# Gelu squares written token by token, and all calls in a new order

### What does this kernel compute?

```python
def _L1_attn_ref(inputs, keys, vals):
    scores = jnp.einsum('bld,sd->bls', inputs, keys)
    g = jax.nn.gelu(scores, approximate=False)
    l2 = jnp.linalg.norm(g, axis=-1, keepdims=True)
    w = g / l2 * jnp.sqrt(512)
    return jnp.einsum('bls,sv->blv', w, vals)

x = _layernorm(x + _L0_attn_ref(x, ...))   # 16 heads, rotary, squared causal scores
x = _layernorm(x + _L0_ffn_ref(x, ...))    # both operands rounded to FP4 in blocks of 16
x = _layernorm(x + _L1_attn_ref(x, ...))   # above
x = _layernorm(x + _L1_ffn_ref(x, ...))    # 128 -> 512 -> 128, gelu
```

### What was edited?

For units 4 to 8 ScalarE writes the square of chunk c and token t at position 4t + c, and no longer at 256c + t, so that the four values that VectorE adds stand side by side. The order of the calls on all engines, the table of PSUM banks, the order in which stages take over the banks, and the places and lengths of the holds (20 matmuls before, 26 after) are new. No other operation differs.

```diff
+        def by_token(u):
+
+            return g_sq[:, 0:NC * wide(u) * P].rearrange("p (t c) -> p t c", c=NC)
...
             def square_g(u):
...
-                act_op(chunks_of(g_sq[:, :], u), chunks_of(g[u % 2][:, :], u), ACT.Square,
-                       scale=1.0 if u < SUMS_FROM else NS ** -0.5).then_inc(s["square_g"], 1)
+                squares = chunks_of(g_sq[:, :], u) if u < SUMS_FROM else by_token(u).rearrange("p t c -> p c t")
+                act_op(squares, chunks_of(g[u % 2][:, :], u), ACT.Square, scale=1.0 if u < SUMS_FROM else NS ** -0.5)\
+                    .then_inc(s["square_g"], 1)
...
             def chunk_sums(u):
                 dve.wait_ge(s["square_g"], u + 1)
                 wait(dve, "turn_sums", u - 1)
-                dve.tensor_reduce(g_sum[:, 0:wide(u) * P], chunks_of(g_sq[:, :], u).rearrange("p c t -> p t c"), AX.X, ALU.add)\
+                dve.tensor_reduce(g_sum[:, 0:wide(u) * P], by_token(u), AX.X, ALU.add)\
                    .then_inc(s["chunk_sums"], 1)
```

The start of TensorE's list, as an example of the new order:

```diff
             project(0)
             project(1)
-            hold("transpose_qk", 0, 8)
+            hold("transpose_qk", 0, 6)
             transpose_qk(0)
+            hold("scores0a", 0, 7)
+            scores0(0)
             project(2)
-            hold("scores0a", 0, 1)
-            scores0(0)
-            hold("scores1b", 0, 4)
             scores1(0)
             transpose_qk(1)
+            add_state(0)
             centre_values(0)
-            hold("centre_w2", 0, 1)
+            transpose_rq(0)
+            hold("scores0a", 1, 5)
+            scores0(1)
             project(3)
-            centre_w2(0)
-            add_state(0)
-            transpose_rq(0)
+            hold("z_state", 0, 3)
+            scores1(1)
+            z_pattern(0)
```

More of the change, by code:

```diff
@@ L49 @@
 BANK = {
-    "project": (1, 5, 1, 1, 6, 5, 5, 5),
-    "transpose_qk": (7, 7, 6, 3, 5, 3, 7, 5),
[4 rows of a table removed]
[L56 to L80, removed]
+    "project": (5, 1, 1, 1, 5, 1, 3, 3),
+    "transpose_qk": (7, 7, 1, 7, 7, 5, 1, 7),
[4 rows of a table added]
+    "centre_values": (2,),
+    "transpose_rq": (1, 4, 3, 4, 6, 3, 7, 6),
+    "z_state": (7, 7, 2, 7, 7, 4, 3, 6),
+    "transpose_feats": (1, 3, 5, 5, 3, 1, 1, 6),
+    "transpose_last": (1, 2, 4, 5, 2, 3, 3, 7),
+    "output_projection": (7, 7, 2, 7, 4, 7, 3, 6, 4),
+    "turn_state": (3, 4, 1, 7, 3, 3, 6),
+    "centre_w2": (7,),
+    "turn_gate_up": (3,),
+    "transpose_xq": (7, 4, 6, 7, 4, 7, 1, 7, 3),
+    "gate": (3, 3, 1, 5, 4, 6, 3, 3, 3),
+    "up": (1, 1, 5, 1, 3, 3, 1, 1, 5),
+    "turn_down": (7,),
+    "transpose_h": (5, 1, 5, 1, 1, 5, 3, 1, 1),
+    "mlp_down": (6, 1, 3, 6, 7, 6, 4, 1, 3),
+    "transpose_x2": (6, 4, 6, 4, 6, 6, 6, 5, 7),
+    "key_scores_b": (6, 4, 5, 4, 6, 1, 1, 7, 3),
+    "key_scores_a": (7, 4, 6, 2, 5, 1, 7, 5, 4),
+    "sum_squares": (4, 2, 4, 1),
+    "weigh_values": (7, 4, 5, 7, 5, 7, 3, 5, 2),
+    "turn_sums": (3, 7, 1, 1, 6, 1, 4, 4, 5),
+    "transpose_x3": (7, 1, 3, 6, 4, 6, 7, 7, 7),
+    "ffn_up_a": (7, 5, 3, 2, 1, 4, 4, 1, 7),
+    "ffn_up_b": (5, 2, 2, 5, 7, 3, 1, 5, 5),
+    "ffn_down": (3, 7, 6, 2, 6, 7, 6, 6, 7),
 }
@@ L752, in _ @@
             output_projection(0)
+            transpose_rq(1)
             turn_state(0)
             project(4)
-            transpose_feats(1)
-            transpose_rq(1)
+            centre_w2(0)
             scores0(2)
             z_state(1)
+            scores1(2)
             turn_state(1)
             z_pattern(1)
-            scores1(2)
+            hold("transpose_last", 2, 2)
             output_projection(1)
+            transpose_feats(2)
+            transpose_last(2)
             transpose_rq(2)
+            transpose_qk(3)
@@ L779, in _ @@
+            transpose_feats(3)
             z_state(2)
             scores1(3)
-            transpose_rq(3)
             z_pattern(2)
-            transpose_feats(3)
+            turn_state(2)
+            transpose_xq(1)
+            output_projection(2)
+            gate(1)
             turn_down(0)
-            output_projection(2)
-            transpose_xq(1)
-            gate(1)
+            transpose_last(3)
+            up(1)
             transpose_h(0)
-            up(1)
+            z_state(3)
@@ L806, in _ @@
-            transpose_feats(4)
-            mlp_down(1)
+            transpose_feats(4)
+            output_projection(3)
+            add_state(4)
+            key_scores_b(0)
+            transpose_h(1)
+            key_scores_a(0)
+            transpose_rq(4)
+            transpose_last(4)
+            mlp_down(1)
+            turn_state(3)
             transpose_xq(2)
             project(7)
-            transpose_last(5)
             gate(2)
-            z_state(4)
             up(2)
             sum_squares(0)
+            transpose_last(5)
@@ L815, in _ @@
+            z_state(4)
             transpose_x2(1)
+            scores0(5)
+            key_scores_b(1)
             turn_state(4)
             z_pattern(4)
-            scores0(5)
+            transpose_qk(6)
+            key_scores_a(1)
+            scores1(5)
             weigh_values_a(0)
-            key_scores_a(1)
-            key_scores_b(1)
-            scores1(5)
+            add_state(5)
+            output_projection(4)
+            weigh_values_b(0)
             turn_sums(0)
-            weigh_values_b(0)
+            sum_squares(1)
@@ L854, in _ @@
             ffn_down_b(0)
+            output_projection(5)
             transpose_xq(4)
             key_scores_a(2)
-            transpose_feats(6)
             transpose_h(3)
             gate(4)
+            mlp_down(3)
+            transpose_feats(6)
             up(4)
-            mlp_down(3)
+            transpose_rq(6)
             scores0(7)
-            transpose_rq(6)
+            z_state(6)
+            sum_squares(2)
+            turn_state(6)
             weigh_values_a(2)
-            z_state(6)
@@ L875, in _ @@
             output_projection(6)
+            transpose_x3(1)
+            key_scores_a(3)
             transpose_xq(5)
-            key_scores_a(3)
+            turn_sums(2)
+            weigh_values_b(2)
             gate(5)
@@ L880, in _ @@
             up(5)
+            ffn_up_a(1)
+            transpose_last(7)
+            transpose_rq(7)
+            scores1(7)
             mlp_down(4)
-            scores1(7)
+            z_state(7)
+            weigh_values_a(3)
+            sum_squares(3)
             ffn_up_b(1)
-            turn_state(6)
-            sum_squares(3)
-            weigh_values_a(3)
-            transpose_rq(7)
-            z_state(7)
-            ffn_up_a(1)
             turn_sums(3)
@@ L892, in _ @@
             transpose_xq(6)
-            transpose_x3(2)
             weigh_values_b(3)
+            transpose_x2(4)
             gate(6)
             output_projection(7)
+            up(6)
             transpose_h(5)
-            up(6)
-            transpose_x2(4)
+            ffn_down_a(1)
+            transpose_x3(2)
+            output_projection(8)
             mlp_down(5)
-            ffn_up_b(2)
-            key_scores_b(4)
-            ffn_down_a(1)
             key_scores_a(4)
             ffn_down_b(1)
-            output_projection(8)
+            key_scores_b(4)
+            ffn_up_a(2)
+            weigh_values_a(4)
+            transpose_x2(5)
+            ffn_up_b(2)
+            key_scores_a(5)
+            transpose_h(6)
             transpose_x3(3)
-            weigh_values_a(4)
-            ffn_up_a(2)
-            transpose_h(6)
             weigh_values_b(4)
-            transpose_x2(5)
             transpose_xq(7)
@@ L915, in _ @@
             turn_sums(4)
-            key_scores_a(5)
+            key_scores_b(5)
             gate(7)
+            ffn_down_a(2)
+            up(7)
             ffn_up_b(3)
-            up(7)
-            key_scores_b(5)
-            ffn_down_a(2)
+            weigh_values_a(5)
+            ffn_down_b(2)
+            ffn_up_a(3)
+            turn_sums(5)
             transpose_x2(6)
-            ffn_down_b(2)
+            transpose_xq(8)
+            transpose_x3(4)
+            weigh_values_b(5)
@@ L941, in _ @@
             ffn_up_a(4)
             transpose_x3(5)
+            transpose_x2(7)
             turn_sums(6)
+            weigh_values_a(6)
+            weigh_values_b(6)
             key_scores_a(7)
             key_scores_b(7)
-            weigh_values_b(6)
+            transpose_h(8)
+            ffn_down_a(4)
+            ffn_up_a(5)
+            mlp_down(8)
             weigh_values_a(7)
-            transpose_h(8)
-            ffn_up_a(5)
-            ffn_up_b(5)
-            mlp_down(8)
-            turn_sums(7)
@@ L1245, in _ @@
             square_qk(0)
+            shift_qk(0)
             square_feats(0)
+            widen_q(0)
             copy_k(0)
-            widen_q(0)
-            shift_qk(0)
+            spread_rq(0)
+            square0a(0)
+            square0b(0)
             square_qk(1)
```

(469 more changed lines are left out.)

425 lines of the change are left out of this document (159 added, 266 removed), and 8 rows, old and new, of the table BANK.

### What did one profiled run look like?

The page is one execution under the profiler, slowest core; times in us unless marked ns, Lnnn a source line. Parts: engine busy times, 40 slices in busy tenths (PEclk is TensorE's granted clock), DMA queues, the critical chain, the costliest instruction groups (busy, mean ns, idle before and its releaser), DMA issues. The chain is left out here.

```text
span 208.6 us, 5566 instructions
## 1 busy us (share of the span) xinstructions
PE 195.1 (94%) x1880; PEld 152.0 (73%) x1880; DVE 174.5 (84%) x419; ACT 162.6 (78%) x426; POOL 84.0 (40%) x115
## 2 busy tenths in 40 slices
PE   7988977998989999999999999999999999999982
PEld 6655644764587678667868876976889887999972
DVE  1599999899999999899998999869989898882410
ACT  2179987998595779996888969668848689689993
POOL 7204429133607401702854082355632513325442
PEclk9999999999999999999999999999999999999999
DMA  6950001010001000000000000000000000001011
GB/s 181 338 184 0 5 3 52 3 50 0 3 2 53 0 3 27 3 0 6 0 0 3 0 5 0 3 2 3 25 3 2 0 28 0 2 25 30 16 35 53
DMA packets 6684, 5.99 MB, mean 29 GB/s; under 512 B 897, under 2 KB 6017, under 8 KB 6657
## 3 DMA queue, kind: packets, MB, share of 16 engines
q1 hardware_dynamic: 6080, 4.79, 7.4%
q10 hardware_dynamic: 576, 0.84, 1.2%
HBM read 4.58 MB, written 1.05 MB: 27 GB/s over the span
## 5 line engine op out<-in xcount | busy, mean ns | idle before, releaser
L2333 POOL TENSOR_SCALAR_AFFINE_SELECT pat<-pat 128x1024 f32<-128x1024 f32 x32 | 37.7, 1196 | 36.2 <-ACT pat L985 36.2
L985 ACT ACTIVATE pat<-psum 128x1024 f32<-128x1024 f32 x32 | 32.2, 1023 | 7.5 <-PE psum L507 7.3
L2316 POOL TENSOR_TENSOR ln_rstd<-ln_sums,minus_half 128x2 f32<-128x2 f32 (+1 forms) x27 | 19.4, 724 | 25.3 <-ACT x L985 25.2
L507 PE MATMUL psum<-q_wide,k_t 32*128 32x512 f32 x128 | 18.2, 638 | 3.5 <-DVE v_raw L1655 1.3
L701 PE MATMUL psum<-down_raw,w_sb 128*128 128x256 f32 (+1 forms) x72 | 17.2, 364 | 0.6 <-ACT down_raw L985 0.6
L985 ACT ACTIVATE x<-y 128x129 f32<-128x129 f32 x47 | 14.2, 309 | 4.4 <-DVE y L1873 3.6
L985 ACT ACTIVATE x<-y,ln_rstd 128x128 f32<-128x128 f32 x47 | 16.1, 402 | 2.0 <-POOL ln_rstd L2316 1.7
L672 PE MATMUL psum<-values,g 128*128 128x128 f32 x128 | 17.0, 277 | 0.0
L672 PEld LDWEIGHTS psum<-values,g 128*128 128x128 f32 x128 | 15.6, 192 | 1.5 <-issue 1.4
L672 PE MATMUL psum<-w_sb,h 128*128 128x128 f32 x128 | 16.6, 276 | 0.0
L2352 POOL TENSOR_TENSOR g_inv<-g_ms,minus_half 128x2 f32<-128x2 f32 (+1 forms) x9 | 7.1, 791 | 22.8 <-DVE g_ms L1887 22.8
(11 more groups left out here) (151 smaller groups left out, 498.0 us busy)
## 6 DMA issues: line engine op xcount, KB each, us to landing
xt_in<-in_x_t SPq DMA_DIRECT2D x8, 128.0 KB, 3.6
x_in<-in_x SPq DMA_DIRECT2D x8, 128.0 KB, 3.4
out_dram<-x SPq DMA_DIRECT2D x7, 128.0 KB, 2.1
gu_raw<-in_w_gu ACTq DMA_DIRECT2D x1, 384.0 KB, 6.5
keys<-in_keys_t SPq DMA_DIRECT2D x1, 256.0 KB, 5.5
g<-in_vals_t SPq DMA_DIRECT2D x1, 256.0 KB, 5.5
w_sb<-in_w SPq DMA_DIRECT2D x1, 256.0 KB, 4.2
h<-in_w_t SPq DMA_DIRECT2D x1, 256.0 KB, 4.0
```

The source lines that it names most:

```text
L507: mm = pe.matmul(at(stage + "ab"[gr // 2], u, 2)[:, gr % 2, :], k_t[u % 2][own, b, :], q_wide[u % 2][own, b, :, :], start=True, stop=True)
L985: return nc.scalar.activation(dst, src, func, **kw)
L2316: pool.tensor_tensor(ln.rstd[:, 0:wide(u)], ln.sums[:, 0:wide(u)], minus_half[:, 0:wide(u)], ALU.pow)\
L2333: pool.affine_select(out=part, in_=part, compare_op=ALU.is_ge, fill=0.0, base=0, pattern=[[0, 2 * HG], [1, P]], channel_multiplier=-1).the ...
```

### How fast was the old version?

| | |
|---|---|
| median of 3 runs | 209.81 us (209.59 to 209.86) |
| profiled execution, its own time | 210.4 us |
| span of its profile | 208.6 us |
| TensorE matmuls (PE) busy | 195.1 us, 94% |
| VectorE (DVE) busy | 174.5 us, 84% |
| ScalarE (ACT) busy | 162.6 us, 78% |
| GpSimd (POOL) busy | 84.0 us, 40% |

### What happened to the run time?

Slower: a run takes 0.79% more time than it did.

The changed kernel took 211.38 us (median of 7 runs, 210.73 to 212.37), the kernel before 209.59 us beside it: ratio 1.0079, 95% interval 1.0056 to 1.0103. It is slower by 0.8%, 1.8 us between the medians; 209.0 us had been forecast.

The account below looks back on a forecast made before the run. The prediction took TensorE to bound the kernel where the change acts. From 209.81 us it took 0.3 us for the last narrow reduction and 0.5 us for the new order and banks: about 209.0 us, range 206.5 to 211.3 us.

Parts of the forecast that it names:

- Two terms of the sum: Whole kernel: 0.3 us less for the last unit's narrow reduction, 0.5 us less for new order and banks.
- a gain of 0.3 us: Last unit's narrow reduction, near the kernel's end: shorter with neighbouring values, 0.1 to 0.4 us won, 0.3 us counted.
- the spread-out write: ScalarE's squares, 1.05 us for 1,024 elements: writing them spread out should cost the same or little more.
- VectorE's room in the last stretch: From 180 us: VectorE works only 8.4 of 15 us, so little of its saving shortens the end.
- The other term: New order and banks: 0.5 us won in idle time of the first 60 us and tail, with a wide error.
- Five chunk reductions: VectorE between 163 and 195 us: 0.8 us less three times and 0.4 us less twice, 3.2 us in all.
- little of the saving lies on the path that sets the end: Of VectorE's 3.2 us, only the last unit's narrow reduction stands near the end: 0.1 to 0.4 us.
- The strongest rival: Middle of the kernel: TensorE newly waits for evictions or a vector result, 1.5 us lost, 211.3 us; slower had chance 0.32.
- the idle time of another stretch: TensorE's idle time from 30 to 60 us, 2.9 us; the rival took half its length, 1.5 us.

### Why was the prediction wrong?

The prediction was 209.0 us, a small gain; the time was 211.38 us, ratio 1.0079 (1.0056 to 1.0103).

**The main cause.** Both parts of the change cost time. The part that the runs isolate is the new layout. It makes ScalarE write its gelu squares at a step of four values (16 bytes), and that about doubles their time: 1.05 to 2.10 us for 1,024 elements (the wide units 4 to 6, with 256 tokens), 0.62 to 1.14 us for 512 (the narrow units 7 and 8, with 128). The narrow squares stand in the new order where ScalarE has no idle time left. Unit 7's makes the gelu behind it 0.41 us later; that gelu empties the PSUM bank which TensorE needs next, so TensorE turns (transposes) this unit's sums 0.42 us later. Unit 8's adds about 0.1 us more, since VectorE's reduction behind it is 0.39 us shorter. In the new order, with the layout for these two units alone, the kernel took 1.0061 (1.0027 to 1.0095) of the time before, with the layout for the three wide units alone 1.0021 (0.9994 to 1.0048), and with the old layout throughout 1.0022 (1.0000 to 1.0044). In the traces the layout adds 0.49 us between the first square that it changes and VectorE's last addition, and the narrow units alone add 0.51 us.

**The steps that failed.** Two terms of the sum had the wrong sign. The layout was put at a gain of 0.3 us. The prediction expected the spread-out write "to cost the same or little more" than 1.05 us. It measured 2.10 us, which gave ScalarE 4.2 us more between 161 and 197 us, more than the 3.1 us that VectorE saved; in the new order the layout lost 0.5 us in the traces. The prediction weighed VectorE's room in the last stretch, but not ScalarE's: between 180 and 195 us that was 12.65 of 15 us busy before, and 13.94 after. The Trainium skill says in "Advanced Engine Details and Errata", section "Memory Cachelines", that SBUF has lines of 16 bytes and that an access that goes to another line than the last one pays. By that rule every write here goes to a new line; the traces agree with the direction, at a factor of 2.0, but no run varied the step, so they do not show that the line is the reason. The other term is the new order: put at a gain of 0.5 us "with a wide error", it lost 0.45 us by the medians and 0.9 us in the traces.

**What was right, and what was luck.** Five chunk reductions on VectorE were forecast to save 3.2 us and saved 3.1. A wide one was put at 1.16 us and took 1.21 us (1.97 us before). The estimate was scaled from 0.795 us for 704 elements, but that figure is the mean of two shapes:

```profile
L1531 DVE TENSOR_REDUCE qh_amax<-h 128x44 f32<-128x704 f32 x7 | 6.1, 875 | 0.1
L1531 DVE TENSOR_REDUCE qh_amax<-h 128x22 f32<-128x352 f32 x2 | 1.0, 516 | 0.0
```

Scaled from 0.875 us it would have been 1.27 us, so the nearness is in part luck. The prediction also said that little of the saving lies on the path that sets the end. In the old order the new layout alone did take 0.9998 (0.9976 to 1.0020) of the time, but not for that reason. There two waits of ScalarE for layernorm inputs from VectorE (0.6 and 0.2 us) ended ahead of unit 7's square, which helped to pay for the longer squares: a gain and a loss cancelled.

**The new order.** The prediction counted 0.5 us won in the first 60 us and the tail. With the old layout the new order took 1.0022 (1.0000 to 1.0044) of the time, a loss of 0.45 us at the middle of the interval. In the profiled executions, from TensorE's first transpose of q and k to the end, the kernel before took 197.5 us and the new order with the old layout 198.4 us. Up to 150 us after that transpose TensorE had been busy nearly as long in both, 140.0 us before and 139.9 us in the new order, without the warming matmuls: on balance nothing was won in the first 60 us or lost to the six more holds. Most of the 0.9 us lies behind that. There TensorE's weight loads wait longer. From 161 us on, the new order with the old layout (what waited, for what, us in total, times, longest):

```profile
PEld psum L401 <- DVE gu_raw L1881: 1.5, 4, 0.6
PEld psum L718 <- POOL gu_raw L2365: 0.9, 1, 0.9
PEld psum L704 <- ACT down_raw L988: 0.4, 1, 0.4
PEld psum L401 <- issue: 0.4, 1, 0.4
PEld psum L618 <- DVE hq L1581: 0.3, 1, 0.3
```

and the kernel before:

```profile
PEld psum L398 <- DVE gu_raw L1878: 0.9, 3, 0.5
PEld psum L715 <- POOL gu_raw L2362: 0.9, 1, 0.9
PEld psum L701 <- ACT down_raw L985: 0.8, 1, 0.8
PEld psum L615 <- DVE hq L1578: 0.2, 1, 0.2
```

That is 3.5 us against 2.8 us. The largest difference is the wait for VectorE's reduced chunks, four waits and 1.5 us where the old order had three and 0.9 us; 0.4 us of another wait is won. That these waits are the order's cost is read from the traces and was not isolated by a run. An attempt to mend the tail by calling the last unit's key scores, square and sum earlier, with calls of other units pushed back for it, did not make it faster: 1.0096 (1.0060 to 1.0133), beside 1.0077 (1.0047 to 1.0107) of the changed kernel, and its trace is 0.7 us longer from the first transpose to the end. So the runs give no support to a late start of the last unit as the cause.

How the whole loss divides between the two parts stays open. By the medians the order alone lost 0.45 us of the 1.5 to 1.8 us, so the layout took the larger part; in the traces, one execution of each kernel, the order lost 0.9 us and the layout 0.5 us.

**The way to the other side.** The strongest rival in the prediction was a new wait of TensorE in the middle, for an eviction or a vector result, at 211.3 us. Such waits came: in the changed kernel TensorE waits 0.26 us for the gelu that empties its bank and 0.22 us for unit 8's reduction. But the place was another: from 90 to 120 us TensorE stayed full, and the waits came in the last 20 us. That the size came near is luck, as its 1.5 us were taken from the idle time of another stretch.

### What carries over to other kernels?

When a layout is changed so that the reader finds neighbours, price the writer too: the strided side moves to the other engine, where in this kernel a write at a step of 16 bytes took twice the time of a dense one. Price an operation at the place where it stands: three squares that grew by 1.05 us cost nothing with idle time behind them, and two that grew by 0.52 us with none behind them cost 0.5 us. A good layout in one order can be a bad one in another, so test the two parts of such a change apart, and read the stretch behind the changed operation for the engine that has no gaps there.

### What did the runs show of the hardware?

ScalarE's square of 1,024 float32 values in each partition took 1.05 us with a dense write and 2.09 us at a step of 16 bytes (512 values: 0.62 and 1.14 us). VectorE's reduction of four values took 1.97 us for 1,024 values read at 1,024 bytes apart and 1.21 us side by side (512 values, 512 bytes apart: 1.07 and 0.69 us). The factors for 1,024 values, 2.0 and 1.6, were the same in the old order and in the new one.
